# Cross-attention with a full-height key mask, kv input gathered by DMA, one copy less, and a new order of the queues

## The diff under test

- The key mask was one partition with all batches; now batch b lies in partition b, repeated four times along the row. The product that opens a unit of scores has 128 rows instead of one: its stationary operand is column b of the bf16 identity, repeated 128 times.
- The input of the keys and values is put together in one tile by DMA, x from SBUF too, so that ScalarE normalises it in two instructions instead of four.
- x is turned from its place; the copy made for that on ScalarE goes.
- The best key of a head comes from one reduction of four heads, no longer from four eight-best instructions; the last gate is summed by the instruction that masks it.
- Two small negations on GpSimd go; the first nine sums of the experts (lin) lie in PSUM.
- All four lists of pieces have a new order. A list's step was also cut at another place, so the offsets of two lists can't be compared one to one.

```diff
-        key_mask = sb("key_mask", [1, BATCH, SEQ], BF16)
+        key_mask = sb("key_mask", [P, 4, SEQ], BF16)
...
-                nc.scalar.activation(key_mask[:, :, :], mask_u8[:, :, :], ACT.Copy, bias=NEG,
+                nc.scalar.activation(key_mask[:, :, :], mask_u8[:, :].rearrange("p (i s) -> p i s", i=1)
+                                     .broadcast_to([P, 4, SEQ]), ACT.Copy, bias=NEG,
                                      scale=-NEG).then_inc(mask_ready, 1)
...
-        c_row = [sb(f"c_row{p}", [P, DIM]) for p in range(2)]
+        kv_in = [sb(f"kv_in{p}", [P, 2, DIM]) for p in range(2)]
...
-        x_now = sb("x_now", [P, DIM])
         x_t = [sb(f"ex_t{p}", [P, P]) for p in range(2)]
         best_x = sb("best_x", [P, FH])
-        best_y = sb("best_y", [P, FH, 8])
+        best_y = sb("best_y", [P, FH])
...
+        lin = bank[:, 6, FFN + 8:FFN + 8 + EXP]
...
-                    wait(sp, kv_hat_done, 4 * (n.t - 1))
+                    wait(sp, kv_hat_done, 2 * (n.t - 1))
                     for b in range(2):
-                        sp.dma_start(c_row[n.slot][SEQ * (1 - b):SEQ * (2 - b), :],
-                                     ctx_in[bass.ds(n.t * P + SEQ * b, SEQ), :]).then_inc(c_loaded[n.slot], 16)
+                        own = slice(SEQ * b, SEQ * b + SEQ)
+                        sp.dma_start(kv_in[n.slot][SEQ * (1 - b):SEQ * (2 - b), b, :],
+                                     ctx_in[bass.ds(n.t * P + SEQ * b, SEQ), :]).then_inc(kv_loaded[n.slot], 16)
+                        sp.dma_start(kv_in[n.slot][own, b, :], X[own, n.t, :]).then_inc(kv_loaded[n.slot], 16)
...
-                    pe.wait_ge(x_staged, r.t + 1)
+                    pe.wait_ge(x_normed, r.t + 1)
                     wait(pe, y_read, r.t + 2 if r.at(1).real() else PAIRS)
-                    last = nc.tensor.transpose(x_turn_ps, x_now[:, :], ident[:, :])
+                    last = nc.tensor.transpose(x_turn_ps, X[:, r.t, :], ident[:, :])
...
-                nc.tensor.matmul(ps[:, :, SEQ * (1 - b):SEQ * (2 - b)], onesb_row[:, :],
-                                 key_mask[:, 2 * n.t + b, :].rearrange("a (i s) -> a i s", i=1)
-                                 .broadcast_to([1, 4, SEQ]), start=True, stop=False, skip_group_check=True)
+                nc.tensor.matmul(ps[:, :, SEQ * (1 - b):SEQ * (2 - b)],
+                                 identb[:, bass.ds(2 * n.t + b, 1)].broadcast_to([P, P]), key_mask[:, :, :],
+                                 start=True, stop=False, skip_group_check=True)
...
             def step(s):
-                turn(s.at(-1), 2)
-                similarities(s.at(-3), 1)
-                scores(s, 0)
-                queries(s, 2)
-                similarities(s.at(-3), 2)
-                turn(s.at(-1), 3)
-                values(s.at(-1), 2)
-                expert_turn(s.at(-5))
+                values(s.at(-1), 3)
                 expert_hidden(s.at(-4))
-                queries(s, 3)
-                scores(s, 1)
-                expert_out(s.at(-5))
-                values(s.at(-1), 3)
-                similarities(s.at(-3), 3)
                 scores(s, 2)
                 output(s.at(-1))
                 turn(s, 0)
@@ -932,10 +917,22 @@
                 inputs_turn(s.at(1), s.at(-2))
                 values(s, 0)
                 turn(s, 1)
+                queries(s.at(1), 0)
                 similarities(s.at(-2), 0)
-                queries(s.at(1), 0)
+                turn(s, 2)
+                queries(s.at(1), 1)
                 values(s, 1)
-                queries(s.at(1), 1)
+                similarities(s.at(-2), 1)
+                scores(s.at(1), 0)
+                queries(s.at(1), 2)
+                scores(s.at(1), 1)
+                expert_turn(s.at(-4))
+                similarities(s.at(-2), 2)
+                turn(s, 3)
+                values(s, 2)
+                queries(s.at(1), 3)
+                expert_out(s.at(-4))
+                similarities(s.at(-2), 3)
             steps(step)
...
-                for half in range(2):
-                    r = slice(SEQ * half, SEQ * half + SEQ)
-                    nc.scalar.activation(kv_hat[r, half, :], X[r, n.t, :], ACT.Identity, bias=kv_shift[r, 0:1],
-                                         scale=kv_rstd[r, 0:1]).then_inc(kv_hat_done, 1)
-                    nc.scalar.activation(kv_hat[r, 1 - half, :], c_row[n.slot][r, :], ACT.Identity,
-                                         bias=kv_shift[r, 1:2], scale=kv_rstd[r, 1:2]).then_inc(kv_hat_done, 1)
+                for b in range(2):
+                    nc.scalar.activation(kv_hat[:, b, :], kv_in[n.slot][:, b, :], ACT.Identity, bias=kv_shift[:, b:b + 1],
+                                         scale=kv_rstd[:, b:b + 1]).then_inc(kv_hat_done, 1)
...
             def step(s):
+                turn_copy(s, 3)
+                z_copy(s, 2)
                 q_copy(s.at(1), 3)
                 z_copy(s, 3)
                 kv_norm(s.at(2))
+                exps(s.at(1), 1)
                 out_norm(s.at(-1))
-                exps(s.at(1), 1)
-                stage_x(s.at(-1))
                 turn_copy(s.at(1), 0)
                 exps(s.at(1), 2)
-                result_norm(s.at(-5))
                 inputs_copy(s.at(1), s.at(2), s.at(-1))
                 z_copy(s.at(1), 0)
                 turn_copy(s.at(1), 1)
+                result_norm(s.at(-5))
                 q_copy(s.at(2), 0)
                 exps(s.at(1), 3)
                 q_copy(s.at(2), 1)
@@ -1069,9 +1057,7 @@
                 z_copy(s.at(1), 1)
                 gelu(s.at(-3))
                 q_copy(s.at(2), 2)
-                turn_copy(s.at(1), 3)
                 act_copy(s.at(-3))
-                z_copy(s.at(1), 2)
                 exps(s.at(2), 0)
             steps(step)
...
+                    wait(pool, o_rstd_done, 2 * n.t + 2)
+                    nc.gpsimd.tensor_scalar(o_shift[:, :], o_mv[:, 1, 0:1], o_rstd[:, 1:2], -1.0, ALU.mult,
...
             def step(s):
-                gather(s.at(-5), (6, 7))
-                out_scale(s.at(-3), 1)
-                scale(s.at(-1), 0)
-                result_scale(s.at(-7))
-                kv_affine(s)
-                scale(s.at(-1), 1)
-                bias_x(s.at(-2))
-                out_scale(s.at(-2), 0)
-                scale(s.at(-1), 2)
-                gather(s.at(-4), (0, 1, 2))
-                scale(s.at(-1), 3)
-                gather(s.at(-4), (3, 4, 5))
-                kv_scales(s.at(1))
+                out_scale(s.at(-2), 1)
+                bias_x(s.at(-1))
+                kv_affine(s.at(1))
+                scale(s, 1)
+                out_scale(s.at(-1), 0)
+                result_scale(s.at(-6))
+                scale(s, 2)
+                gather(s.at(-3), (3, 4, 5))
+                scale(s, 3)
+                gather(s.at(-3), (0, 1, 2))
+                gather(s.at(-3), (6, 7))
+                kv_scales(s.at(2))
+                scale(s.at(1), 0)
             steps(step)
...
-                for h in range(4):
-                    nc.vector.max(best_y[:, 4 * (c - 2) + h, :], sims_of(c)[:, h, :]).then_inc(tops_y_done, 1)
+                nc.vector.tensor_reduce(best_y[:, 4 * (c - 2):4 * (c - 1)], sims_of(c), AX_X,
+                                        ALU.max).then_inc(tops_y_done, 1)
...
-                    last = nc.vector.max_index(key_y[:, i, :], best_y[:, i, :], sims_of(c)[:, h, :])
+                    last = nc.vector.max_index(key_y[:, i, :], best_y[:, i:i + 1].broadcast_to([P, 8]),
+                                               sims_of(c)[:, h, :])
...
-                dve.wait_ge(gate_done, 3 * n.t + 1)
-                nc.vector.tensor_tensor(gate_out[:, :], gate_all[:, :], gate[n.slot][:, 0:FH],
-                                        ALU.subtract).then_inc(gate_done, 1)
-
-            def route_5(n):
-                if not n.real():
-                    return
-                dve.wait_ge(gate_done, 3 * n.t + 2)
-                nc.vector.tensor_reduce(gate[n.slot][:, FH:EXP], gate_out[:, :], AX_X, ALU.add).then_inc(gate_done, 1)
+                dve.wait_ge(index_done, n.t + 1)
+                dve.wait_ge(gate_all_done, n.t + 1)
+                wait(dve, lout_g_done, n.t - 1)
+                nc.vector.scalar_tensor_tensor(gate_out[:, :], index[n.slot][:, :], float(LAST) - 0.5, gate_all[:, :],
+                                               ALU.is_gt, ALU.mult,
+                                               accum_out=gate[n.slot][:, FH:EXP]).then_inc(gate_done, 1)
...
             def step(s):
-                route_4(s.at(-4))
-                key_tops(s.at(-3), 2)
-                tops(s, 0)
-                louts(s.at(-5), (4, 5))
-                louts(s.at(-5), (6, 7))
-                key_places(s.at(-3), 2)
-                tops(s, 1)
-                resid_start(s.at(-5))
-                out_aggregate_2(s.at(-2))
-                lout_last(s.at(-5))
```

(128 more changed lines are left out.)

## The computation

```python
x = layernorm(x + self_attention(x))                      # 16 heads of 8
# cross-attention: latents = x, 16 heads of 64
kv = concat([layer_norm(ctx), layer_norm(x)]) @ Wkv;  q = layer_norm(x) @ Wq
sim = q @ k.T * scale, masked by mask[batch, key] on the context keys
x = layernorm(x + layer_norm(softmax(sim) @ v @ Wout))
# experts: per token and head, the best of 128 x 128 key pairs names one row
sx, ix = top_k(x-half similarities); sy, iy = top_k(y-half)
scores, pk = top_k(sx + sy);  index = ix * 128 + iy;  gate = relu(scores)
hidden = gelu(x @ W_in.T + sum_h (x . in_a[index]) * gate * in_b[index])
out = hidden @ W_out.T + sum_h (hidden . out_a[index]) * gate * out_b[index]
x = layernorm(x + out)
```

## Where the time went without the edit

| what | value |
|---|---|
| time, median of 3 runs | 1907.74 us (1907.01 to 1908.51) |
| profiled execution | 1907.7 us, its span 1906.0 us |
| mean granted clock of TensorE | 0.971 |
| busy over the span | PE 1795.5, PEld 1335.8, DVE 1699.3, ACT 1476.4, POOL 1279.3 us |
| output products (L875) from 1000 to 1226 us | 320 instructions, 32 for a pair |
| waits of PE from 1000 to 1226 us | none listed |

### Its profile

One profiled execution on the slowest core, in us unless ns is written; L12 is line 12 of the kernel. 1 busy time (PEld: TensorE's weight loads), 2 busy tenths in 40 slices (PEclk: granted clock), 3 DMA queues, 4 the chain that ended last, 5 costly groups with the idle time before them and its releaser, 6 DMA issues.

```text
span 1906.0 us, 51539 instructions
## 1 busy us (share of the span) xinstructions
PE 1795.5 (94%) x14762; PEld 1335.8 (70%) x14762; DVE 1699.3 (89%) x7655; ACT 1476.4 (77%) x4486; POOL 1279.3 (67%) x2139
## 2 busy tenths in 40 slices
PE   5999999599999999999999999999999999999962
PEld 3777777477777777777777777777777777777731
DVE  4888888326999999999999999999999999999997
ACT  3888888477888887888888888878888888888742
POOL 3122221246788888888888888888888888888763
PEclk8999999799999999999999999999999999999975
DMA  4222222000010000111011111011111111110000
GB/s 115 55 56 57 58 58 55 20 6 20 24 26 24 24 22 21 33 27 31 24 28 29 31 26 28 25 27 28 26 27 29 29 26 27 25 30 22 22 23 18
DMA packets 121182, 61.01 MB, mean 32 GB/s; under 512 B 73201, under 2 KB 112497, under 8 KB 120901
## 3 DMA queue, kind: packets, MB, share of 16 engines
q1 hardware_dynamic: 79942, 29.93, 6.1%
q0 software_dynamic: 40960, 27.78, 6.0%
HBM read 227.03 MB, written 4.19 MB: 121 GB/s over the span
## 4 chain that ended last, share of the span: by engine, by line
PE 76%; DVE 2%; issue 1%; ACT 1%; POOL 1%; DMA 0%; SPq 0%; DVEq 0%; POOLq 0%; ACTq 0%
PE bank L848 15%; PE bank L832 13%; PE bank L884 12%; PE bank L875 12%; PE bank L866 11%; PE bank L858 6%; PE bank L843 3%; PE bank L910 1%; PE bank L893 1%; PE bank L815 1%; PE bank L901 1%; DVE bank L1392 1%; PE bank L819 0%; POOL rows L1152 0%; DVE bank L1436 0%
## 5 line engine op out<-in xcount | busy, mean ns | idle before, releaser
L1152 POOL DMA_INDIRECT rows<-in_table,index x512 | 534.6, 1044 | 146.9 <-issue 143.8
L1010 ACT ACTIVATE xprobs<-bank,ntop 128x128 f32<-128x128 f32 x1024 | 357.4, 361 | 0.6 <-DVE ntop L1193 0.6
L1139 POOL TENSOR_TENSOR xprobs<-xprobs,xinv 128x512 f32<-128x512 f32 x256 | 265.9, 1039 | 104.0 <-DVE xinv L1201 97.2
L832 PEld LDWEIGHTS bank<-kv_t,fold_a 128*128 128x128 f32 x2048 | 261.7, 194 | 81.8 <-issue 77.6
L848 PE MATMUL bank<-kv_t,xq_t 128*128 128x128 f32 x2048 | 298.2, 289 | 0.0
L884 PE MATMUL bank<-fold_g,ex_t 128*128 128x512 f32 x512 | 275.8, 621 | 17.0 <-DVE row_hit L1276 11.0
L832 PE MATMUL bank<-kv_t,fold_a 128*128 128x128 f32 x2048 | 278.6, 280 | 2.0 <-ACT xq_t L1000 1.6
L848 PEld LDWEIGHTS bank<-kv_t,xq_t 128*128 128x128 f32 x2048 | 249.3, 192 | 30.9 <-issue 0.4
L866 PE MATMUL bank<-xprobs_t,kv 128*128 128x512 f32 x512 | 263.1, 596 | 0.0
L1392 DVE SCALAR_TENSOR_TENSOR bank<-rows,lin_g,bank 128x256 f32<-128x256 f32 x512 | 245.7, 480 | 0.5
L1019 ACT ACTIVATE xprobs_t<-bank 128x512 f32<-128x512 f32 x256 | 153.2, 598 | 114.3 <-PE bank L858 114.3
(11 more groups left out here) (167 smaller groups left out, 3772.2 us busy)
## 6 DMA issues: line engine op xcount, KB each, us to landing
x_t<-in_xT SPq DMA_DIRECT2D x128, 64.0 KB, 2.1
rows<-in_table,index POOLq DMA_INDIRECT x512
xqk_t<-in_xT SPq DMA_DIRECT2D x64, 64.0 KB, 2.9
x_row<-in_x SPq DMA_DIRECT2D x64, 64.0 KB, 2.3
c_row<-in_ctx SPq DMA_DIRECT2D x128, 32.0 KB
result<-result SPq DMA_DIRECT2D x64, 64.0 KB, 1.5
factors<-in_wq_t SPq DMA_DIRECT2D x1, 512.0 KB, 4.9
factors<-in_wk_t SPq DMA_DIRECT2D x1, 512.0 KB, 6.2
```

The lines of the kernel that those rows point to most:

```text
L832: last = nc.tensor.matmul(q_ps[:, h * P:(h + 1) * P], fold_a[:, 4 * c + h, :], x_tokens, start=True, stop=True)
L1010: nc.scalar.activation(probs[u % 2][:, i, :], scores_ps[u % 2][:, i * P:(i + 1) * P], ACT.Exp, bias=ntop[u % 2][:, i:i + 1], accum_out=tot ...
L1139: nc.gpsimd.tensor_tensor(probs[u % 2][:, :, :], probs[u % 2][:, :, :], inv[u % 2][:, :].rearrange("p (i k) -> p i k", k=1).broadcast_to([ ...
L1152: nc.gpsimd.indirect_dma_start(out=rows[n.slot][:, h, :], out_offset=None, in_=table, in_offset=bass.IndirectOffsetOnAxis(ap=index[n.slot] ...
```

## Measured

Run time went down by 3.5%.

The changed kernel takes 1840.4 us (median of 4 runs, 1838.6 to 1844.3) against 1907.4 us: 67 us less, a ratio of 0.9654 with a 95% interval of 0.9634 to 0.9673. The profiled execution has a span of 1842.5 us.

The account below looks back on a forecast made before the run. TensorE, always busy, was taken to set the pace, with VectorE close behind at 97%. Three quarters of 54 us, 41 us, plus 5 us for the tail made 1862 us, with 8 chances in 10 between 1832 and 1890.

Parts of the forecast that it names:

- main cause: At the mask product, TensorE's mask load and next scores load are exposed; with 128 rows both go under the product before.
- 0.2 us a mask product: TensorE's saving from hiding two loads, 0.09 and about 0.12 us, at four mask products: 0.8 us a pair, 54 us.
- a flat quarter off for two engines at 98%: TensorE and VectorE disturb each other, so only three quarters of the 54 us is taken: 41 us.
- the tail: Behind the last scores, a chain mostly on VectorE; new lists bring the last experts' pieces half a step forward: 5 us.
- off the path: What ScalarE sheds, two normalisations and a copy, was claimed to lie off the path; no saving was counted.
- VectorE's share: VectorE's work a pair falls from 21.9 to about 21.4 us, just under TensorE's 21.8; two reductions save 0.44 us.
- The way to a slower kernel: New lists put one piece ahead of what it waits for; TensorE stands 0.3 us more per pair, 19 us: 1927 us.

## Afterwards

### Why the prediction was right

The prediction was 1862 us, between 1832 and 1890, faster with 0.9; the kernel takes 1840.4 us. The direction and the main cause were right, and the gain came out 21 us larger than the sum. That the time lies inside the range is in part luck: a cost that the prediction did not see, 23 us for late DMAs, stood against gains that it had too small, and without this cost the kernel takes 1817.4 us, below the range.

**The main cause.** The mask product had one row while all products around it have 128, and TensorE loaded neither it nor the next operand under a running product: both loads started only at 1121.16 and 1121.37 us, with their products. With the full-height mask alone the kernel went from 1906.6 to 1875.9 us; with the one-row mask put back into the changed kernel it rose from 1840.4 to 1889.8 us; and with a mask of 64 rows it took 1888.0 us, as slow as with one. The prediction read that from two loads that start only with their products.

**The step that was mis-sized: 0.2 us a mask product.** The prediction counted the two exposed loads, 0.09 and 0.12 us. Measured from start to start there are three parts: 0.09 us at the end of the product before, 0.10 us in the mask, 0.11 us in the first scores, 0.30 us in all, 1.2 us a pair and 77 us in 64 pairs instead of 54. The time that was won is less: 49 us in the new lists, 31 us in the old ones. Of two starts of neighbouring products the piece *ahead* of the mask has to be measured as well: its end was overlooked.

**The step that was wrong in kind: a flat quarter off for two engines at 98%.** No such tax shows. With three kv_in buffers TensorE was busy in 300.0 and VectorE in 299.5 of 300 us, at 21.39 us for most pairs, 0.2 us more than TensorE's products with the 1.2 us taken off (22.40 us a pair with the one-row mask). What is lost is lost mostly in single waits. In the old lists the freeing of the output's bank came too late once the mask was cheap: TensorE waited 0.74 us a pair for it, and the mask alone brought 31 us. Moving only that piece three places up brought 13 more (1862.9 us); what then remained was VectorE's, with 21.6 us of work and 0.37 us of waiting for ScalarE in a pair of 22.0. Moving the piece down in the changed kernel cost 21 us (1861.3 us). The prediction gave the new lists nothing but the tail; with the mask at full height they brought 37 us (1877.1 with the old lists, 1840.4 with the new).

**What it called off the path: the kv input by DMA.** In the old lists the new pieces were worth nothing in sum (1875.9 us with the mask alone, 1877.1 us with all of them), which fits the prediction's view that what ScalarE sheds lies off the path. But the prediction did not look at what replaced it. The DMAs of x stand in SyncE's queue with the stores of the results and land 3 to 5 us after their issue; in 21 steps of the changed kernel such a landing lay in the chain, 22.48 us a step on average, against 21.45 in the 38 others, the first three and the last left out. With a third buffer and the DMAs of the kv input issued a step earlier the kernel took 1817.4 us: the change had lost 23 us there.

**VectorE's share.** A fall from 21.9 to about 21.4 us of work a pair was predicted. From 700 to 1600 us VectorE was busy for 98.0% of the time after, at 21.68 us a pair on average, which gives 21.2 us; with three buffers it was 21.4. That was right, though the start was read a little low (the steady steps before took 22.80 us and not 22.6, and 96.8% of that is 22.1), and one term went the other way: see the last section.

**The tail: 5 us expected, none found.** From the start of the last output product to the end lie 78.9 us before and 79.1 us after. The experts' pieces do stand earlier in the lists, but the tail did not shorten; why was not tried.

**The way to a slower kernel** was a piece put ahead of what it waits for, at 19 us or more. Something like it was real: VectorE came to its first work on the kv input before the DMA had landed, which cost 23 us where the rest brought 90.

### What to carry to other kernels

In a stream of full-height products, one of 1 or 64 rows cost more than itself here: make it full height, for instance by selecting a row with a column of the identity, and look for loads that start only with their product. When an engine's list gets shorter, ask which other engine frees the bank it comes to next, because that piece now has to come earlier too. An input that a DMA now brings has to be asked for early enough for its slowest landing; here that took one more buffer, and the uneven steps of the chain showed it.

### What the runs showed of the hardware

- A load of 64 rows is as exposed as one of a single row between products of 128 rows: 0.30 us for each against a full-height one, with the load starting at its product's start.
- The stationary operand of the full-height mask reads one bf16 column 128 times over, and its load takes 98 ns on average, against 91 ns for the one row of ones.
- Sums that VectorE accumulates into PSUM were dearer than into SBUF. From 1000 to 1226 us, the read of the accumulator behind the products of lins, after (into PSUM) and before (into SBUF):

```profile
L1352 DVE DVE_READ_ACCUMULATOR2_ANT bank<- 128x1 f32 x88 | 12.0, 136 | 0.0
```

```profile
L1373 DVE DVE_READ_ACCUMULATOR2_ANT lin<- 128x1 f32 x80 | 6.3, 79 | 0.0
```

  The read takes 136 ns instead of 79, and from one lins to the next lie 0.25 us instead of 0.21: 0.3 us a pair of VectorE's time, most of what the single reductions save (eight eight-best instructions at 0.22 us against two reductions at 0.68, 0.4 us a pair).
- The transfers of x into kv_in, 32 KB each from SBUF to SBUF, landed 2.9 to 4.8 us after their issue in the steps where the chain shows it.
